# Reordering the opening of an eight-core transformer layer: tables, loads, deviations, token shift and value weights

**Profiler page.** One profiled execution on the slowest core, in us unless ns is written; L12 is line 12 of the kernel. 1 busy time (PEld: TensorE's weight loads), 2 busy tenths in 40 slices (PEclk: granted clock), 3 DMA queues, 4 the chain that ended last, 5 costly groups with the idle time before them and its releaser, 6 DMA issues.

```text
span 209.5 us, 3657 instructions; the slowest of 8 cores (206.4 to 209.5 us)
## 1 busy us (share of the span) xinstructions
PE 195.4 (93%) x1196; PEld 170.0 (81%) x1196; DVE 139.6 (67%) x325; ACT 140.2 (67%) x303; POOL 129.2 (62%) x80
## 2 busy tenths in 40 slices
PE   7299999989999999999999999987989999999993
PEld 2067778878898898789888899873979999999993
DVE  2569899766975677596668779578395535352654
ACT  3462677988798899768878978768346576574230
POOL 0056837898978999997679950007038877986000
PEclk9969999999999999999999999999699999999998
DMA  6999930899203006009400000000600663520001
GB/s 154 277 305 330 324 107 3 207 267 298 84 0 100 3 0 193 12 6 224 173 3 0 2 3 0 0 3 0 205 22 0 228 223 108 199 75 0 0 3 50
DMA packets 6498, 21.96 MB, mean 105 GB/s; under 512 B 848, under 2 KB 1360, under 8 KB 6480
## 3 DMA queue, kind: packets, MB, share of 16 engines
q1 hardware_dynamic: 6480, 21.73, 34.0%
HBM read 21.46 MB, written 0.26 MB: 104 GB/s over the span
## 4 chain that ended last, share of the span: by engine, by line
PE 53%; DVE 17%; POOL 12%; issue 8%; ACT 5%; DMA 4%; SPq 1%; DVEq 0%; ACTq 0%; POOLq 0%
PE PS L378 15%; PE PS L379 13%; PE PS L380 13%; POOL rot_lo L1117 4%; DMA id_f<-ident 4%; DVE sinx L902 3%; DVE sinx L901 3%; POOL rot_f L1144 3%; PE PS L455 3%; PE PS L579 3%; DVE o_lo L891 2%; PE PS L441 2%; POOL gu_lo L1117 2%; ACT prob L682 1%; POOL qk_lo L1117 1%
## 5 line engine op out<-in xcount | busy, mean ns | idle before, releaser
L1117 POOL TENSOR_TENSOR gu_lo<-raw_gu,gu_hi 128x768 fp32r<-128x768 f32 x16 | 29.5, 1860 | 23.5 <-ACT gu_hi L616 23.5
L1117 POOL TENSOR_TENSOR rot_lo<-rot_f,rot_hi 128x768 fp32r<-128x768 f32 x14 | 25.8, 1841 | 11.4 <-ACT rot_hi L616 11.4
L1144 POOL TENSOR_TENSOR rot_f<-cosx,sinx 128x768 f32<-128x768 f32 x14 | 28.0, 2000 | 3.8 <-DVE sinx L902 3.7
L1083 DVE SCALAR_TENSOR_TENSOR hv<-PS,w_tok,sil 128x96 f32<-128x96 f32 x56 | 13.9, 310 | 23.7 <-PE PS L380 23.7
L898 DVE TENSOR_TENSOR cosx<-PS,rope_sb 128x768 f32<-128x768 f32 x16 | 15.3, 957 | 18.4 <-PE PS L380 18.3
L682 ACT ACTIVATE prob<-PS,negmax 128x512 f32<-128x512 f32 (+1 forms) x32 | 18.3, 577 | 12.0 <-DVE negmax L909 11.9
L1117 POOL TENSOR_TENSOR qk_lo<-raw_qk,qk_hi 128x512 fp32r<-128x512 f32 x16 | 21.8, 1363 | 2.6 <-ACT qk_hi L616 2.5
L378 PE MATMUL PS<-h_hi,qk_hi 128*128 128x512 f32 (+1 forms) x64 | 22.1, 345 | 0.7 <-DVE sinx L902 0.4
L378 PE MATMUL PS<-gu_hi,h_hi 128*128 128x384 f32 x64 | 22.5, 352 | 0.1
L380 PE MATMUL PS<-gu_hi,h_lo 128*128 128x384 f32 x64 | 22.2, 346 | 0.0
L379 PE MATMUL PS<-gu_lo,h_hi 128*128 128x384 f32 x64 | 22.2, 346 | 0.0
(11 more groups left out here) (123 smaller groups left out, 564.8 us busy)
## 6 DMA issues: line engine op xcount, KB each, us to landing
raw_gu<-wgu SPq DMA_DIRECT2D x8, 768.0 KB, 6.8
raw_qk<-wqk SPq DMA_DIRECT2D x8, 512.0 KB, 4.8
raw_d<-wd SPq DMA_DIRECT2D x8, 384.0 KB, 6.0
raw_v<-wv SPq DMA_DIRECT2D x4, 512.0 KB, 9.8
raw_o<-wo SPq DMA_DIRECT2D x4, 512.0 KB, 10.1
wcols_sb<-wcols SPq DMA_DIRECT2D x2, 512.0 KB, 9.5
rope_sb<-rope SPq DMA_DIRECT2D x1, 768.0 KB, 10.8
xn<-x SPq DMA_DIRECT2D x2, 256.0 KB, 3.9
```

The source lines that it names most:

```text
L1083: last = nc.vector.scalar_tensor_tensor(hv[:, s % HV, cols], PS[:, BK_UP[s % 2], cols], w_tok[:, t, g * GE + e:g * GE + e + 1], sil[:, s % ...
L1117: return nc.gpsimd.tensor_tensor(dst, src, hi.bitcast(F32), ALU.subtract)
L1144: nc.gpsimd.tensor_tensor(rot_f[:, :], cosx[:, :], sinx[:, :], ALU.add).then_inc(rotated, 1)
```

**Starting point.**

| what | value |
|---|---|
| median of 3 runs | 210.78 us |
| the profiled execution's own time | 211.32 us |
| its span on the slowest core (core 3) | 209.5 us |
| span of the other cores | 206.4 to 207.9 us |
| PE busy | 195.4 us (93%) |
| DVE busy | 139.6 us (67%) |
| ACT busy | 140.2 us (67%) |
| POOL busy | 129.2 us (62%) |
| chain of waits, share by engine | PE 53%, DVE 17%, POOL 12%, issue 8%, ACT 5%, DMA 4% |

**Computes.**

```python
mod = (_silu(c) @ wmod).reshape(4, 6, 1, 256)
sa, ca, ga, sb, cb, gb = (mod[:, i] for i in range(6))
...
h = _layernorm(x, axis=-1) * (1 + ca) + sa      # (x - mean) / sqrt(var + 1e-5)
x = x + ga * attention(h, wq, wk, wv, wo)       # causal, rotary, softmax
h = _layernorm(x, axis=-1) * (1 + cb) + sb
x = x + gb * experts(h)                         # router, top 8 of 32, silu(gate) * up, down
```

**Change tried.** There are five parts. ACT's first table is that of Silu; POOL makes 1/deviation (add epsilon, then power -0.5), and ACT takes no part before the tokens are turned. The loads are issued in the order x, x, c, identity, columns of the modulation. The scale and shift writes back to the PSUM bank that it read (`h_f` is gone; the banks of a half are adjacent, so one copy reads both). ACT splits the first value weights after the high part of the first half of the tokens, not before both halves, and the first query and key weights after the second half; DVE makes the low part of the second chunk of those value weights, after POOL's first chunk and between its work for the two halves. TensorE projects value block 1 ahead of the first query and key projection.

```diff
@@ -53,7 +53,7 @@
 BK_K, BK_Q, BK_V, BK_Y = 0, 1, 6, 7
 BK_S = [3, 2]
 BK_T = [5, 4]
-BK_H = [[2, 4], [3, 5]]
+BK_H = [[2, 3], [4, 5]]
 BK_ROWS = 0
 
 BK_GATE, BK_UP, BK_TURN = [0, 1], [2, 3], [4, 5]
@@ -76,6 +76,8 @@
         id_f = sb("id_f", [P, P])
         ones = sb("ones", [P, 1])
         epsilon = sb("epsilon", [P, 1])
+        minus_half = sb("minus_half", [P, 1])
+        var_eps = sb("var_eps", [P, TB])
         idle = sb("idle", [P, T], BF16)
         table_load = sb("table_load", [P, 4])
         rw_sb = sb("rw_sb", [P, C, E])
@@ -120,7 +122,6 @@
         v_lo = ab("v_lo", [P, 2, C, VG * D], F32R)
 
         xn = ab("xn", [P, TB, M])
-        h_f = ab("h_f", [P, C, T])
         h_hi = ab("h_hi", [P, C, T], F32R)
         h_lo = ab("h_lo", [P, C, T], F32R)
         rope_sb = ab("rope_sb", [P, 2, T + Q])
@@ -177,6 +178,10 @@
             return PS[:, BK_V if m >= LATE else BK_S[0], Q:2 * Q]
 
 
+        def turned_h(half):
+
+            return PS[:, BK_H[half][0]:BK_H[half][1] + 1, 0:Q]
+
         last_out = [PS[:, BK_ROWS, 0:P], PS[:, BK_S[0], Q:Q + P]]
         Yp = PS[:, BK_Y, :].rearrange("p (t m) -> p t m", t=QT)
         last_y = [Yp[:, 0, :], PS[:, BK_S[1], 0:M]]
@@ -207,6 +212,8 @@
         dve_step = sem("dve_step")
         var_ready = sem("var_ready")
         std_ready = sem("std_ready")
+        var_padded = sem("var_padded")
+        rstd_ready = sem("rstd_ready")
         normed = sem("normed")
         h_turned = sem("h_turned")
         h_dve = sem("h_dve")
@@ -333,10 +340,10 @@
                 sp.dma_start(raw_d[:, g % 2], wd[g]).then_inc(ld_d[g % 2], 16)
 
             sp.dma_start(xn[:, 0:2, :], x[:, 0:2, :]).then_inc(ld_x[0], 16)
+            sp.dma_start(xn[:, 2:4, :], x[:, 2:4, :]).then_inc(ld_x[1], 16)
             sp.dma_start(c_both[:, :], c_rows).then_inc(ld_c, 16)
-            sp.dma_start(xn[:, 2:4, :], x[:, 2:4, :]).then_inc(ld_x[1], 16)
+            sp.dma_start(id_f[:, :], ident).then_inc(ld_id, 16)
             sp.dma_start(wcols_sb[:, 0], wcols[:, 0]).then_inc(ld_mod[0], 16)
-            sp.dma_start(id_f[:, :], ident).then_inc(ld_id, 16)
             load_v(0)
             load_qk(0)
             sp.dma_start(wcols_sb[:, 1], wcols[:, 1]).then_inc(ld_mod[1], 16)
@@ -496,9 +503,9 @@
             keep_warm(WARM_TURN[1], BK_Y)
             pe.wait_ge(hlo_done[0], 1)
             project_v(0)
+            project_v(1)
             pe.wait_ge(hlo_done[1], 1)
             project_qk(0)
-            project_v(1)
             project_v(2)
             project_qk(1)
             project_v(3)
@@ -696,20 +703,15 @@
                      PS[:, BK_T[t], 0:KEYS[t]].rearrange("p (k q) -> p k q", q=P)).then_inc(pt_out, 1)
 
             def deviation(n, std, variance):
-                act.wait_ge(var_ready, n)
+                act.wait_ge(var_ready, 2 + n)
                 nc.scalar.activation(std, variance, ACT.Sqrt, bias=epsilon[:, :]).then_inc(std_ready, 1)
 
             act.wait_ge(ones_set, 1)
-            load_table(0, ACT.Sqrt)
-            for half in range(2):
-                blocks = slice(2 * half, 2 * half + 2)
-                deviation(half + 1, rstd[:, blocks], meanvar[:, blocks, 1])
+            load_table(0, ACT.Silu)
             act.wait_ge(ld_c, 16)
             nc.scalar.activation(c_row, c_row, ACT.Silu).then_inc(silu_c, 1)
             nc.scalar.activation(c_silu[:, :, :], c_both[:, M:M + C].unsqueeze(2).to_broadcast([P, C, P]),
                                  ACT.Silu).then_inc(silu_c, 1)
-            for c in range(C):
-                split_v(0, c)
 
             def shift_scale(dst, src, slot, b):
 
@@ -721,12 +723,14 @@
             for half in range(2):
                 tok = slice(half * Q, (half + 1) * Q)
                 act.wait_ge(h_turned, half + 1)
-                shift_scale(h_f[:, 1, tok], PS[:, BK_H[half][1], 0:Q], 0, 1).then_inc(h_act, 1)
-                if half == 1:
-                    split_qk(0)
+                shift_scale(PS[:, BK_H[half][1], 0:Q], PS[:, BK_H[half][1], 0:Q], 0, 1).then_inc(h_act, 1)
                 act.wait_ge(h_act, half + 1)
                 act.wait_ge(h_dve, half + 1)
-                copy(h_hi[:, :, tok], h_f[:, :, tok]).then_inc(hhi_done, 1)
+                copy(h_hi[:, :, tok], turned_h(half)).then_inc(hhi_done, 1)
+                if half == 0:
+                    for c in range(C):
+                        split_v(0, c)
+            split_qk(0)
             split_qk(1)
             split_qk(2)
             v_copy(0)
@@ -782,7 +786,7 @@
 
             for t in range(QT):
                 tok = slice(t * P, (t + 1) * P)
-                deviation(3 + t, rstd2[:, t:t + 1], meanvar2[:, t, 1:2])
+                deviation(1 + t, rstd2[:, t:t + 1], meanvar2[:, t, 1:2])
                 if t == 0:
                     for turn in NORM_TURNS:
                         split_expert(*turn)
@@ -833,12 +837,14 @@
                 settle(nc.vector.reciprocal(dst, dst))
 
             def norm(half):
+                dve.wait_ge(rstd_ready, half + 1)
                 for j in range(2 * half, 2 * half + 2):
                     nc.vector.tensor_scalar(xn[:, j, :], xn[:, j, :], meanvar[:, j, 0:1], rstd[:, j:j + 1],
                                             ALU.subtract, ALU.mult).then_inc(normed, 1)
 
 
             nc.vector.memset(idle[:, :], 0.0).then_inc(idle_set, 1)
+            nc.vector.memset(minus_half[:, :], -0.5)
             nc.vector.memset(epsilon[:, :], EPS)
             nc.vector.memset(ones[:, :], 1.0).then_inc(ones_set, 1)
             def moments(half):
@@ -863,27 +869,29 @@
                 dve.wait_ge(cols_ready, 2 * C * (n + 1))
 
             def shifted_tokens(half):
-                tok = slice(half * Q, (half + 1) * Q)
                 dve.wait_ge(h_turned, half + 1)
-                nc.vector.tensor_scalar(h_f[:, 0, tok], PS[:, BK_H[half][0], 0:Q], mod[:, C:C + 1], mod[:, 0:1],
+                nc.vector.tensor_scalar(PS[:, BK_H[half][0], 0:Q], PS[:, BK_H[half][0], 0:Q], mod[:, C:C + 1], mod[:, 0:1],
                                         ALU.mult, ALU.add).then_inc(h_dve, 1)
 
             def low_tokens(half):
                 tok = slice(half * Q, (half + 1) * Q)
                 dve.wait_ge(hhi_done, half + 1)
-                nc.vector.tensor_tensor(h_lo[:, :, tok], h_f[:, :, tok], h_hi[:, :, tok].bitcast(F32),
+                nc.vector.tensor_tensor(h_lo[:, :, tok], turned_h(half), h_hi[:, :, tok].bitcast(F32),
                                         ALU.subtract).then_inc(hlo_done[half], 1)
 
             for half in range(2):
                 moments(half)
             for half in range(2):
-                inverse_deviation(half + 1, rstd[:, 2 * half:2 * half + 2])
                 norm(half)
             mod_columns(0)
-            for half in range(2):
-                shifted_tokens(half)
-            for half in range(2):
-                low_tokens(half)
+            shifted_tokens(0)
+            low_tokens(0)
+            dve.wait_ge(wlo_v, 1)
+            dve.wait_ge(whi_v, C)
+            nc.vector.tensor_tensor(v_lo[:, 0, 1], raw_v[:, 0, 1], v_hi[:, 0, 1].bitcast(F32),
+                                    ALU.subtract).then_inc(wlo_v, 1)
+            shifted_tokens(1)
+            low_tokens(1)
             mod_columns(1)
 
             def low_o(m):
@@ -1003,7 +1011,7 @@
                 nc.vector.bn_aggr(meanvar2[:, t, :], stats2[:, t, :]).then_inc(var_ready, 1)
 
             def norm2(t):
-                inverse_deviation(3 + t, rstd2[:, t:t + 1])
+                inverse_deviation(1 + t, rstd2[:, t:t + 1])
                 nc.vector.tensor_scalar(x1n[:, t, :], x1[:, t, :], meanvar2[:, t, 0:1], rstd2[:, t:t + 1],
                                         ALU.subtract, ALU.mult).then_inc(normed2, 1)
 
@@ -1147,8 +1155,19 @@
                 pool.wait_ge(rothi_done, m + 1)
                 low(rot_lo[:, m % 2], rot_f[:, :], rot_hi[:, m % 2]).then_inc(rotlo_done, 1)
 
-            for c in range(C):
-                low_v(0, c)
+            def inverse_deviation(half):
+                blocks = slice(2 * half, 2 * half + 2)
+                pool.wait_ge(var_ready, half + 1)
+                nc.gpsimd.tensor_tensor(var_eps[:, blocks], meanvar[:, blocks, 1], epsilon[:, :].to_broadcast([P, 2]),
+                                        ALU.add).then_inc(var_padded, 1)
+                pool.wait_ge(var_padded, half + 1)
+                nc.gpsimd.tensor_tensor(rstd[:, blocks], var_eps[:, blocks], minus_half[:, :].to_broadcast([P, 2]),
+                                        ALU.pow).then_inc(rstd_ready, 1)
+
+            pool.wait_ge(ones_set, 1)
+            for half in range(2):
+                inverse_deviation(half)
+            low_v(0, 0)
             for m in range(3):
                 low_qk(m)
             for c in range(C):
```

**After the run.** Change in run time: +0.97%.

The changed kernel took 213.02 us (median of 6 runs, 212.58 to 213.39), the kernel before beside it 210.56 us (6 runs, 210.28 to 211.77). The ratio is 1.0097, 95% interval 1.0071 to 1.0123: slower by about 2.0 us by this ratio, which the text goes by (the two medians lie 2.46 us apart).

The account below looks back on a forecast made before the run. The prediction took the opening to be bound by a chain through DVE and ACT. Rotary products at about 21.5 us instead of 20.24, with no gain from value block 1's advance, summed to +1.3 us: 212.0 us, range 210.5 to 213.2.

Parts of the forecast that it names:

- The shift of the tokens is bound by the load of the modulation columns: Opening: the columns' load, now behind the identity, lands 0.2 us later, so the shift starts near 12.1 us, not 11.86.
- the rival of an earlier landing: Modulation columns' load lands a full microsecond earlier, cancelling the loss: not slower, about 210.6 us; no separate chance given.
- The first value projection starts at 16.0, as before: Value weights, split only after the high tokens, are ready with DVE's second chunk near 16.0 us, so no change.
- The first query and key projection starts at 19.2 and the rotary products at 21.5, 1.3 us late: POOL's low part of the weights ends near 19.2 us, against a 17.73 start before; rotary products about 21.5, not 20.24.
- The cost of the new order: Later value and query/key weight splits on ACT, DVE and POOL delay the first query and key projection: +1.3 us.
- What is lost at this point is hardly regained: At the second query and key projection, released by the rotary products: PE is 93% busy over the span, leaving little recovery.
- the advance of value block 1 buys nothing: On PE, value block 1 was before hidden behind the rotary products, so moving it ahead gains nothing.

**Why the prediction was right in its direction and short in its size.**

The main cause of the slower time is that the first query and key projection starts later (20.16 us against 17.04, medians over the eight cores), for two reasons that add. One is TensorE's clock: an idle stretch (5.12 us in the traced core) now lies between the dummy matmuls and the projections, and the value projections run at a granted clock of 0.50. With 20 more dummy matmuls in that stretch and nothing else changed, the clock stayed at 1.00 and the ratio to the kernel before fell from 1.0097 to 1.0041, 1.2 us. The other is the new order of the value weights on ACT, DVE, POOL and TensorE: with it put back as well, the ratio was 0.9977, another 1.3 us. The two make 2.5 us and not 2.0, as the kernel with both undone lies 0.5 us below the kernel before, within its interval (0.9947 to 1.0008).

The prediction, 212.0 us in a range of 210.5 to 213.2, was a sum of 1.3 us for the new order, with the clock left out. The measured 213.02 us lies inside that range by 0.18 us, and that is partly luck: the range held no term for the clock, which made over half of the loss. Of the events named below, the rotary products are DVE's first work on the first query and key projection, and what the second projection waits for; "by the medians" means over the eight cores. Step by step:

- **The shift of the tokens is bound by the load of the modulation columns, so the earlier identity, the saved table load and POOL's deviations gain nothing there.** Right: the columns' products started at 10.36 us in the traced core after, 10.28 before, and the shift at 11.86 in both, though the transposes were done by 8.13 us. By the medians the shift starts at 11.44 against 11.16, so 0.3 us later (0.2 was expected), and the rival of an earlier landing didn't come about.
- **The first value projection starts at 16.0, as before, since the value weights are split only after the high tokens.** Right: 15.84, and 15.41 against 15.40 by the medians over the cores.
- **The first query and key projection starts at 19.2 and the rotary products at 21.5, 1.3 us late.** This step failed: they started at 21.09 and 23.84 in the traced core, and by the medians the rotary products are 3.1 us late. The prediction let value block 1 fit into the wait for the weights, and took the time of the first query and key projection (2.5 us, less a little slack) from the trace before, where the clock was 1.00. It saw that the transposes would no longer wait for the identity, yet left the dummy matmuls behind them, and the gap that this opens, out of the sum. With the gap filled by 20 more dummy matmuls, the traced core had 19.12 and 21.60, close to the numbers predicted, and by the medians the rotary products were 1.26 us late, against the 1.3 predicted. The missing term is the clock: 1.84 us at the rotary products, 1.2 us of the time.
- **The cost of the new order.** The size was about right: with the clock up, the new order costs 0.0064 of the time, 1.35 us, against the 1.3 of the sum. It was however set against the kernel before; with the clock up the changed kernel is only 0.0041 (0.9 us, 0.4 to 1.4 by the interval) slower than that one. What makes the 0.4 us between the two isn't shown; it could be noise, or a gain of the parts that weren't tried alone (the loads, POOL's power, the shift in PSUM). The reason given was that POOL's low part of the weights comes at 19.2; with TensorE's order put back and the clock kept up, PE waited for exactly that, until 19.12.
- **What is lost at this point is hardly regained, and the advance of value block 1 buys nothing.** Half right. The advance did buy nothing: with the clock kept up, the ratio was 1.0041 with value block 1 ahead and 1.0030 with it back in its old place. But a third of the loss is regained: 3.1 us at the first rotary products (1.84 of the clock and 1.26 of the rest, 20.74 with the clock kept up against 19.48 before) are 2.5 at the second (28.49 against 25.98) and 2.0 in the time. From the first to the second, 5.9 us pass after the change and 6.5 before. TensorE isn't what differs: by the medians the second projection starts 3.04 us behind the first rotary products in both, when DVE is done with them. What differs is DVE's wait for ACT and its own two-input work behind that point: in the traced cores the product `rot_f` took 1.09 us after and 1.55 before, and the rest was equal; on two other cores before, DVE waited 1.46 and 2.07 us for ACT's high part, and on every core after 0.91 or 0.92. Where the last 0.5 us comes back isn't shown; the interval of the ratio (1.5 to 2.6 us) holds 2.5 as well.

On the clock, the Trainium skill, page "TensorE: Matmul & The Clock Gate", section "What's actually happening", has two levels, 1.2 GHz when idle and 2.4 GHz when busy; in the traces the granted clock has these two levels, 0.50 after the gap and 1.00 with the gap filled. The matmuls of 512 columns after the gap start 0.43 us apart at 0.50, which agrees with the 426.7 ns of the same page's section "Wait — 56ns, not 53.3ns?"; at 1.00 they start 0.23 us apart here, where that section has 215.7 ns, and the measurement decides.

**What to carry to other kernels.**

Dummy matmuls that hold the clock are tied to a moment, not to a number: whoever moves work ahead of them must look at when the last one ends and when the first real matmul starts, and count them anew. Too many cost as well: where the clock is already low they take longer and hold the real work back (one core began at 18.73 us and not near 15). Something made ready earlier is worth nothing while another input of the same step (here the modulation columns) still lands at its old time, and the gap that it opens can cost. A weight split moved behind the tokens delays everything that the same engines do next; follow the next consumers, not just the first.

**What the runs showed that was not expected.**

- With its source in PSUM, DVE's low part of the tokens isn't slowed by POOL: 0.69 us for 128x512 in the changed kernel with the old order of the weights, in the middle of POOL's work from 13.01 to 15.50, against 1.58 (3.16 for two) in the kernel before, with both operands in SBUF beside a busy POOL. With both operands in SBUF and POOL idle (`v_lo` at 15.00 in the changed kernel) it is 0.69 as well. The modulation product, two SBUF operands, took 1.52 us beside POOL and 0.42 without. The Trainium skill, "GPSIMD Engine Reference", section "Specifications", has POOL's SBUF interfaces shared with DVE, with contention where a DVE instruction has two SBUF inputs; these durations agree. How much of this gain reaches the end wasn't measured; in the changed kernel PE waited for the value weights (5.12 us, for DVE's `v_lo`) and not for these tokens.
- The power of two columns on POOL took 0.70 to 0.76 us and the sum ahead of it 0.19, for 128x2 elements. It was off the path: the transposes were done by 8.13 us and the columns' products didn't start until 10.36.
- The low level lasted from the start of the real work at 15.84 to about 21.9 us in the traced core, where matmuls were 0.23 us apart again; in the kernel before, the low stretch went from 10.6 to about 13.8. Why the two differ isn't settled, nor why the mean clock from 15.5 to 22 us is 0.51 on one core and 0.81 on another.
